# Layer 0's experts on token rows in expert order, with stacked Q and K written interleaved by partition and layer 1's first weights loaded later

## The chip, the cores and the metric

One NeuronCore of a Trainium2 chip runs the kernel in one launch. The metric is the device time in microseconds of one execution; lower is better. The engines named here are PE (TensorE, the matrix engine), DVE (VectorE), ACT (ScalarE), POOL (GpSimd) and SP (SyncE, which only issues DMAs).

## The reference

Two layers act on x of shape 2 x 512 x 256 (1024 tokens, nearly all in float32). Each layer normalises, mixes tokens, and multiplies the result by the silu of a mixture of experts:

```python
xn = _layernorm(x)
s = _L0_attn_ref(xn, ...)           # causal softmax attention, 16 heads of 16
g = _silu(_L0_ffn_ref(xn, ...))     # 8 experts, top 2
x = x + s * g
xn = _layernorm(x)
s = _L1_attn_ref(xn, ...)           # delta-rule recurrence, 16 key heads, 32 value heads of 128
g = _silu(_L1_ffn_ref(xn, ...))     # 2 shared experts and 16 routed ones, top 2
x = x + s * g
```

The part that changes is layer 0's mixture. The reference computes all eight experts for every token and then picks two:

```python
topk_vals, topk_idx = jax.lax.top_k(xf @ router_w.T, 2)
topk_weights = jax.nn.softmax(topk_vals, axis=-1)
gate = _silu(jnp.einsum('nd,edf->enf', xf, w1))      # d = 256, f = 128
value = jnp.einsum('nd,edf->enf', xf, w2)
expert_out = jnp.einsum('enf,efd->end', gate * value, w3)
out = jnp.sum(expert_out[topk_idx, tok] * topk_weights[..., None], axis=1)
```

## The kernel before

All work is cut into parts with labels such as `("p1", b, g, i)`. A planner, `Plan.arrange` (line 128), holds for each part the engines it passes, a cost on each, what it waits for and how many of the eight PSUM banks it takes. It then simulates the engines: of all ready parts it takes the one with the smallest pair (start time divided by `GRAIN`, rank), where the rank is a number from the code that adds the part plus an offset from the table `RANK`, by label and engine. The outcome is one list of labels for each engine, and each engine runs its list strictly in order. A part that waits therefore stops everything that stands behind it on its engine.

Layer 0, with b the batch (0 or 1):

- LayerNorm, products for Q, K (L951) and V (L958), and the router `rt` (L937).
- The stacks. Q and K are split into a high and a low half, stored to the DRAM tensor `spread` (L810) and loaded back three times over as `KS` and `QS` (L820): high, low, high on 48 of each 64 partitions, so that one matmul gives the product in nearly full precision. One load fills 16 adjacent partitions; twelve loads of 256 KB make the stack of one batch. The next loads on SP are `wab`, `rows`, `nwc`, `cw` and the first two blocks of `WK`, all for layer 1.
- `p1` (L995, L1000): 64 score products whose maximum over the row DVE takes (L1531). `tn` (L1008) and `max` put the row maxima into QS by way of DRAM.
- The softmax, 32 steps: `sc` (scores, L1016), exp on ACT (L1872) into one of three buffers `PT`, `mk` (the causal mask on POOL, L2097), and `pv` (product with V, L1026). After four steps `ov` (L1037) spreads the row sums, DVE takes reciprocals (L1555), and `am` on POOL (L2102) multiplies.
- The experts, dense: for each expert e and batch b `exg` and `exv` (both L977, 512 tokens at a time) and four quarters in `exd` (L985), silu on ACT (L1857), the product on DVE (L1509), and an accumulation into `facc` with the gate, zero for tokens that did not choose e (L1521, L1523). w1, w2 and w3 (3 MB) are loaded at the start (L801 to L803).
- `op` (L1045): the output product, bias, the product with `g0` = silu(facc), and the residual. Then `ln1`, the LayerNorm of layer 1, whose transposes wait for all `exg` and `exv`, since `XH` takes the place of `xnT`.

Layer 1 begins with `gt` (L930, gates), then key, query and value convolutions (`ck`, `cq`, `cv`; DVE L1644), the router, `cnt` (L1147 to L1153, how many tokens each expert got) and `places` (on DVE, L1405 to L1458: for each place in expert order, which token stands there). Its routed experts already run on token rows: POOL gathers weights (`rowi`, L2151) and rows (`toki`, L2135) with indirect DMAs, PE transposes 128 x 256 tiles (`sT`, L1169) and multiplies (`su` L1178, `sd` L1186), results go to `rows_out` in DRAM, and POOL gathers them back (`posi`, L2162). They are spread between the 64 units of the recurrence, which fill the rest of the span.

## Time and profile before

| | |
|---|---|
| median of 3 runs | 1399.83 us (1396.74 to 1400.55) |
| the profiled execution | 1396.87 us, its span 1395.1 us |
| PE busy | 1330.6 us, 95% of the span |
| DVE busy | 1127.0 us, 81% |
| ACT busy | 947.3 us, 68% |
| POOL busy | 697.2 us, 50% |
| mean granted clock of PE | 0.98 |

The profile is of one execution. Its own time is 1.77 us more than the span, which runs from its first to its last instruction. Times in the rows below are microseconds from the start of the span. PEclk is the clock that PE was granted, 1.00 being 2.4 GHz and 0.50 being 1.2 GHz. A float32 matmul appears as two records, so a count of 128 stands for 64 matmuls.

### The profile page before, as it was taken

What the parts mean: (1) busy time and instruction counts of PE and PEld (TensorE: products, weight loads), DVE (VectorE), ACT (ScalarE), POOL (GpSimd) and SP (SyncE); (2) the same over time, 40 slices, a digit from 0 to 9 for tenths busy, and PEclk for the clock granted to TensorE, in tenths of its full rate; (3) what the DMA queues carried; (4) which work ended last, traced back from release to release, by engine and by line L of the source; (5) the groups of instructions that cost most, each with busy time, mean ns of one, the idle gap of its engine ahead of it and who ended that gap; (6) DMA issues with size and microseconds to landing.
All of it is one profiled execution on the core that took longest, in us unless ns stands there. A gap on an engine that the chain in (4) does not pass through costs nothing.

```text
span 1395.1 us, 32580 instructions
## 1 busy us (share of the span) xinstructions
PE 1330.6 (95%) x12308; PEld 1088.5 (78%) x12308; DVE 1127.0 (81%) x2294; ACT 947.3 (68%) x2607; POOL 697.2 (50%) x806
## 2 busy tenths in 40 slices
PE   6999999788999999999999999999999998999997
PEld 3544446566888888888988898989888987889896
DVE  4487436889978888879798879797979898978886
ACT  3105752376777768786878787777777776787774
POOL 8012222328744475474655555655646558546431
PEclk9979999889999999999999999999999999999999
DMA  9950001212211121121211311312212113101000
GB/s 323 125 76 1 4 0 46 77 34 69 49 30 32 34 89 33 37 83 42 81 43 32 87 37 37 87 31 79 49 27 80 33 41 116 38 26 33 23 2 32
DMA packets 59508, 76.69 MB, mean 55 GB/s; under 512 B 6200, under 2 KB 46776, under 8 KB 59352
## 3 DMA queue, kind: packets, MB, share of 16 engines
q1 hardware_dynamic: 54616, 60.31, 17.4%
q0 software_dynamic: 4736, 14.29, 3.6%
q8 instruction: 99, 1.62, 0.5%
q14 instruction: 57, 0.47, 0.1%
HBM read 62.92 MB, written 11.67 MB: 53 GB/s over the span
## 4 chain that ended last, share of the span: by engine, by line
PE 62%; DVE 20%; ACT 6%; issue 4%; DMA 3%; POOL 3%; SPq 0%; POOLq 0%; DVEq 0%; ACTq 0%
PE ps L930 11%; PE ps L1313 6%; DVE yv L1644 4%; PE ps L977 4%; PE ps L1266 3%; DMA RC<-crow 3%; PE ps L1295 2%; DVE yk L1644 2%; PE ps L1282 2%; PE ps L1228 2%; PE ps L1218 2%; PE ps L985 2%; PE ps L1231 2%; PE ps L1267 2%; PE ps L1291 2%
## 5 line engine op out<-in xcount | busy, mean ns | idle before, releaser
L1988 ACT ACTIVATE XY<-ps 128x512 f16<-128x512 f32 x384 | 220.8, 598 | 71.5 <-PE ps L1231 70.2
L1734 DVE TENSOR_TENSOR ZL<-ps,cst 128x256 f16<-128x256 f32 x384 | 154.4, 417 | 33.8 <-PE ps L1218 33.0
L1644 DVE SCALAR_TENSOR_TENSOR yv<-ps,cw,yv 128x511 f32<-128x511 f32 (+2 forms) x192 | 143.3, 746 | 7.0 <-ACT yv L1925 2.3
L930 PE MATMUL ps<-XH,WVh 128*128 128x256 f32 (+1 forms) x384 | 133.0, 346 | 1.2 <-ACT hT L1973 1.2
L1313 PE MATMUL ps<-WO,OGT 128*128 128x256 f32 x512 | 126.8, 391 | 2.4 <-DVE OGT L1806 2.2
L930 PE MATMUL ps<-XH,WVl 128*128 128x256 f32 (+1 forms) x384 | 122.6, 319 | 0.0
L930 PE MATMUL ps<-XL,WVh 128*128 128x256 f32 (+1 forms) x384 | 122.4, 319 | 0.0
L2181 POOL TENSOR_TENSOR RC<-RC,dec 128x512 f32<-128x512 f32 x64 | 69.1, 1080 | 95.5 <-DMA RC<-crow 95.4
L1228 PE MATMUL ps<-ZL,XY 128*128 128x64 f16 x1536 | 105.6, 193 | 5.1 <-DVE ZL L1734 4.1
L2021 ACT ACTIVATE sq<-O 128x128 bf16<-128x128 f32 x256 | 79.3, 310 | 38.6 <-DVE O L1793 16.2
L1231 PE MATMUL ps<-XY,ZL 128*128 128x64 f16 x1536 | 105.1, 193 | 0.0
L1218 PEld LDWEIGHTS ps<-XY,LT 128*128 128x128 f16 x1536 | 80.3, 98 | 30.8 <-issue 12.4
L1313 PEld LDWEIGHTS ps<-WO,OGT 128*128 128x128 f32 x512 | 93.4, 192 | 13.6 <-issue 1.6
L1218 PE MATMUL ps<-XY,LT 128*128 128x64 f16 x1536 | 100.6, 193 | 3.2 <-ACT XY L1988 1.8
L1228 PEld LDWEIGHTS ps<-ZL,XY 128*128 128x128 f16 x1536 | 78.6, 98 | 30.2 <-issue 14.0
L2027 ACT ACTIVATE O<-O,small 128x128 f32<-128x128 f32 x256 | 82.3, 409 | 11.3 <-POOL small L2212 11.3
L1295 PEld LDWEIGHTS ps<-De,PT 128*128 128x128 f32 x512 | 74.5, 191 | 8.0 <-ACT De L2012 1.8
L1295 PE MATMUL ps<-De,PT 128*128 128x128 f32 x512 | 78.4, 278 | 1.7 <-ACT De L2012 1.6
L2210 POOL TENSOR_SCALAR small<-small 128x4 f32<-128x4 f32 x64 | 12.4, 194 | 128.9 <-ACT sq L2021 126.5
L2202 POOL TENSOR_TENSOR XY<-LT,cst 128x512 f16<-128x512 f16 x64 | 74.8, 1168 | 4.0 <-DVE W L1755 1.1
L930 PEld LDWEIGHTS ps<-XH,WVl 128*128 128x128 f32 x384 | 72.2, 188 | 5.7
L930 PEld LDWEIGHTS ps<-XH,WVh 128*128 128x128 f32 x384 | 72.6, 189 | 4.6 <-ACT hT L1973 1.5
...
## 6 DMA issues: line engine op xcount, KB each, us to landing
RC<-crow SPq DMA_DIRECT2D x128, 128.0 KB, 4.0
...
```

Source lines behind the costliest of these rows:

```text
L930: m = pe.matmul(o, a, b, start=c + k == 0, stop=c == 1 and k == 2)
L1218: m = pe.matmul(ps[:, bk, 64 * l:64 * l + 64], LT[:, u % 3, l, :], half(xy(u, 0)[:, l, :], k, 0), start=True, stop=True)
L1228: pe.matmul(ps[:, bk, 64 * l:64 * l + 64], y, half(z, k, 0), start=True, stop=True)
L1231: m = pe.matmul(ps[:, bk, 256 + 64 * l:320 + 64 * l], z, half(y, k, 1), start=True, stop=True)
L1295: m = pe.matmul(ps[:, bk, 256 + 128 * v:384 + 128 * v], PT[:, u % 4, 2 * b + v, :], De[:, b, v, :], start=True, stop=True)
L1313: m = pe.matmul(ps[:, bk, 256 * b:256 * b + 256], OGT[:, 2 * b + v, :], WO[:, h % 2, v, :], start=v == 0, stop=v == 1)
L1644: m = dve.scalar_tensor_tensor(out=dst[:, k:512], in0=ps[:, bk, 0:512 - k], scalar=cw[:, h, j, 3 - k:4 - k], in1=dst[:, k:512], op0=ALU.mu ...
L1734: leave(dve.tensor_tensor(half(ZL[:, k - 2], k, 0), p, lv(k), ALU.mult), "a", u, k)
L1988: leave(act.activation(changed(u, k), ps[:, bank("b", u, k), :].rearrange("p (c n t) -> p c n t", c=2, t=1 << (k - 1)), ACT.Copy), "b", u, k)
L2021: act.activation(sq[:, 1, :], O[:, u % 2, l, :], ACT.Square, accum_out=so[:, u % 2, l:l + 1]).then_inc(s_sqo, 1)
L2027: m = act.activation(O[:, u % 2, l, :], O[:, u % 2, l, :], ACT.Copy, scale=ro[:, u % 2, l:l + 1])
L2202: pool.tensor_tensor(xy(u, 1), LT[:, u % 3], spread4(cst[:, C_Y1:C_Y1 + 128]), ALU.mult).then_inc(s_y1, 1)
```

## The change

The dense experts go. For each token its two experts are chosen (`choose`), and the 2048 pairs of token and expert are put into expert order in tiles of 128 rows, so that no tile holds two experts: at most 23 tiles (`TILES0`), in six groups of four (the last has three). `cnt0`, `places` and `slot0` make the tables as layer 1 does, with 8 experts. For each tile POOL gathers 128 x 768 numbers of weights (`sw0`, from `ud0`, in which w1, w2 and w3 are joined by the host) and 128 token rows (`sr0`) from `xn0d`, a copy in DRAM that SP stores between stack 0 and stack 1. A group is transposed (`sT0`), multiplied (`sg0`, `sv0`, `sd0`) and stored (`ss0`) to `rows_out0`. When all are stored, POOL gathers two rows for each token (`cb0`, sixteen gathers), and DVE adds them with their weights into `facc`. Group g's rows wait for the transposes of group g - 1, and its weights for `sd0` of group g - 2.

Besides: the stacks' loads write every third partition instead of 16 adjacent ones; w1, w2 and w3 are not loaded at the start; `wab`, `rows`, `nwc`, `cw` and the first `WK` blocks are loaded after the first `max`, and what POOL makes of them (`spg`, `fWK`) waits for the second; `op` is split into `op` and `om`, of which only `om` waits for the experts; `ln1` no longer waits for them. The table `RANK` has new numbers throughout (80 rows of it are not shown), `GRAIN` and one `DELAY` of the planner change, and so does the order in layer 1.

```diff
-    GRAIN = 0.09700
-    DELAY = {"PE": 0.22, "DVE": 0.18, "ACT": 0.24, "POOL": 0.19, "SP": 0.1, "DMA": 0.1}
+    GRAIN = 0.02000
+    DELAY = {"PE": 0.22, "DVE": 0.18, "ACT": 0.24, "POOL": 0.19, "SP": 0.1, "DMA": 2.0}
...
-    P.add(("tp", 2), -160, ("DVE", 3.0, (("tp", 1), "ACT")))
-    for k in range(16):
-        e, b = divmod(k, 2)
-        rank = -100 + 2 * k
-        old = [(("exd", *divmod(k - 3, 2), q), "PE") for q in range(2)] if k > 2 else []
-        x, y = ("exg", e, b), ("exv", e, b)
-        P.add(x, rank, ("PE", 1.81), ("ACT", 0.62, *old), takes=True, gives=x)
-        P.add(y, rank + 1, ("PE", 1.81), ("DVE", 0.6, (x, "ACT")), takes=True, gives=y)
+    P.add(("tp", 2), -160, ("DVE", 1.5, (("tp", 1), "ACT")))
+    P.add(("xr0",), -900, ("SP", 5.0, (("stack", 0), "SP")))
+    P.add(("cnt0",), -500, ("PE", 3.5, (("tp", 2), "DVE")), ("DVE", 9.0), takes=True, gives=("cnt0",))
+    P.add(("slot0",), -500, ("PE", 1.2, (("cnt0",), "DVE")), ("DVE", 0.2), takes=True, gives=("slot0",))
+    for g in range(GROUPS0):
+        rank = -400 + 6 * g
+        tiles = range(4 * g, 4 * g + tiles_of(g, TILES0))
+        old = [(("sd0", g - 2, q), "PE") for q in range(2)] if g > 1 else []
+        for t in tiles:
+            P.add(("sw0", t), rank, ("POOL", 1.0, (("cnt0",), "DVE"), (("sd0", g - 2, t % 4 // 2), "PE") if g > 1 else (("xr0",), "SP")), ("DMA", 1.9))
+            P.add(("sr0", t), rank, ("POOL", 1.0, (("slot0",), "DVE"), (("sT0", g - 1), "PE") if g else None), ("DMA", 0.8))
+        P.add(("sT0", g), rank, ("PE", 0.88, *[(("sr0", t), "DMA") for t in tiles]),
+              ("ACT", 0.91, (("sv0", g - 1), "PE") if g else None), takes=2, gives=("sT0", g))
+        P.add(("sg0", g), rank + 1, ("PE", 1.85, (("sT0", g), "ACT"), *[(("sw0", t), "DMA") for t in tiles]),
+              ("ACT", 0.62, *old), takes=True, gives=("sg0", g))
+        P.add(("sv0", g), rank + 2, ("PE", 1.85, (("sg0", g), "PE")), ("DVE", 0.6, (("sg0", g), "ACT")), takes=True, gives=("sv0", g))
...
-            P.add(z, rank + 2, ("PE", 0.86, (y, "DVE")), ("DVE", 0.8, (("exd", e - 1, b, q), "DVE") if e else (("tp", 2), "DVE")),
-                  takes=True, gives=z)
+            P.add(("sd0", g, q), rank + 3, ("PE", 0.92, (("sv0", g), "DVE")), ("DVE", 0.6, (("ss0", g - 1), "DMA") if g else None), takes=True, gives=("sd0", g, q))
+        P.add(("ss0", g), rank + 3, ("SP", 0.4, (("sd0", g, 0), "DVE"), (("sd0", g, 1), "DVE")), ("DMA", 2.6))
+    for n in range(NT):
+        P.add(("cb0", n), -400 + n, ("POOL", 2.2, (("ss0", GROUPS0 - 1), "DMA"), (("cb0", n - 4), "DVE") if n > 3 else None),
+              ("DMA", 0.8), ("DVE", 0.8))
     for b in range(2):
-        P.add(("g0", b), -60, ("ACT", 1.7, *[(("exd", 7, b, q), "DVE") for q in range(2)], (("g0", 0), "ACT") if b else None))
+        P.add(("g0", b), -200, ("ACT", 1.7, *[(("cb0", n), "DVE") for n in range(4 * b, 4 * b + 4)]))
 
 
 def plan_softmax0(P):
-    P.add(("stack", 0), -300, ("SP", 20.0))
-    P.add(("stack", 1), -300, ("SP", 26.0, (("stack", 0), "SP")))
+    P.add(("stack", 0), -900, ("SP", 4.0))
+    P.add(("stack", 1), -900, ("SP", 13.0, (("xr0",), "SP")))
...
-              ("DVE", 1.2, (("g0", b), "ACT"), (("op", n - 1), "DVE") if n else None), takes=True, gives=("op", n))
+              ("DVE", 0.34, (("ss0", GROUPS0 - 1), "DMA")), takes=True, gives=("op", n))
+        P.add(("om", n), -90 + 60 * b, ("DVE", 0.8, (("op", n), "DVE"), (("g0", b), "ACT"), (("om", n - 1), "DVE") if n else None))
...
-    experts = [((w, *divmod(k, 2)), "PE") for w in ("exg", "exv") for k in range(16)]
...
-        P.add(("ln1", n), -90 + 60 * b, ("PE", 0.22, (("nr2", b), "DVE"), *experts, old[0]),
+        P.add(("ln1", n), -90 + 60 * b, ("PE", 0.22, (("nr2", b), "DVE"), old[0]),
               ("ACT", 0.4, old[1]), ("DVE", 0.42, old[2]), takes=True, gives=("ln1", n))
-    P.add(("spg",), -100, ("POOL", 1.0))
+    P.add(("spg",), -100, ("POOL", 1.0, (("max", 1), "SP")))
...
-        P.add(("fWK", h), -100, ("POOL", 1.9))
-    end = ("op", NT - 1), "DVE"
+        P.add(("fWK", h), -100, ("POOL", 1.9, (("max", 1), "SP")))
+    end = ("om", NT - 1), "DVE"
...
+                if b == 1:
+                    w.wait_ge(s_xn[0], NT)
+                    sp.dma_start(xn0d.rearrange("(n p) d -> p n d", p=128), st[:]).then_inc(d_xr0, 16)
                 at = slice(512 * b, 512 * b + 512)
                 for q, dst, parts in ((1, KS, (0, 1, 0)), (0, QS, (0, 0, 1))):
                     for k, part in enumerate(parts):
                         src = spread[part, 256 * q:256 * q + 256, at].rearrange("(g r c) n -> r c g n", r=2, c=16)
                         w.wait_ge(d_spread[q, part], 32)
                         for r in range(2):
-                            sp.dma_start(dst[64 * r + 16 * k:64 * r + 16 * k + 16, :, at].bitcast(F32),
+                            sp.dma_start(dst[64 * r + k:64 * r + 48:3, :, at].bitcast(F32),
                                          src[r]).then_inc(d_stack[b], 16)
-            sp.dma_start(wab[:], chunked(A["wab"])).then_inc(d_l1, 16)
-            sp.dma_start(rows[:], A["rows"]).then_inc(d_l1, 16)
-            sp.dma_start(nwc[:], A["nw"]).then_inc(d_l1, 16)
-            sp.dma_start(cw[:].rearrange("p h j k -> p (h j k)"), A["cw"]).then_inc(d_l1, 16)
...
-            fetch(WK, "WK", 0, d_WK)
-            fetch(WK, "WK", 1, d_WK)
...
+                    if b == 0:
+                        sp.dma_start(wab[:], chunked(A["wab"])).then_inc(d_l1, 16)
+                        sp.dma_start(rows[:], A["rows"]).then_inc(d_l1, 16)
+                        sp.dma_start(nwc[:], A["nw"]).then_inc(d_l1, 16)
+                        sp.dma_start(cw[:].rearrange("p h j k -> p (h j k)"), A["cw"]).then_inc(d_l1, 16)
+                        fetch(WK, "WK", 0, d_WK)
+                        fetch(WK, "WK", 1, d_WK)
...
+                elif what == "sd0":
+                    g, q = x[1:]
+                    bk = enter(*x)
+                    w.wait_ge(*done("sv0", g))
+                    for k in range(2 * q, min(2 * q + 2, tiles_of(g, TILES0))):
+                        m = pe.matmul(ps[:, bk, 256 * (k % 2):256 * (k % 2) + 256], hT0[:, g % 2, 128 * k:128 * k + 128],
+                                      weights0[g % 2][k][:, 512:768], start=True, stop=True)
...
+                    for q in range(2):
+                        w.wait_ge(*full("sd0", GROUPS0 - 1, q))
+                    leave(dve.tensor_tensor(st[:, n, :], ps[:, bank(*x), 0:D], bo[:], ALU.add), *x)
+                elif what == "om":
+                    n = x[1]
+                    w.wait_ge(*done("op", n))
                     w.wait_ge(s_g0, n + 1)
-                    leave(dve.tensor_tensor(st[:, n, :], ps[:, bank(*x), 0:D], bo[:], ALU.add), *x)
...
+                elif x[0] == "sr0":
+                    t = x[1]
+                    g, k = divmod(t, 4)
+                    w.wait_ge(*done("slot0"))
+                    if g:
+                        w.wait_ge(*full("sT0", g - 1))
+                    else:
+                        w.wait_ge(d_xr0, 16)
+                    pool.indirect_dma_start(rows0[:, k, :], None, xn0d, bass.IndirectOffsetOnAxis(ap=toki[:, t:t + 1], axis=0)
+                                            ).then_inc(d_in0[k], 16)
+                elif x[0] == "sw0":
+                    t = x[1]
+                    g, k = divmod(t, 4)
+                    w.wait_ge(s_pos[0], 13)
+                    if g > 1:
+                        w.wait_ge(*full("sd0", g - 2, k // 2))
...
+                    pool.indirect_dma_start(weights0[g % 2][k], None, A["ud0"],
+                                            bass.IndirectOffsetOnAxis(ap=rowi[:, t:t + 1], axis=0)).then_inc(d_wt0[g % 2][k], 16)
+                elif x[0] == "cb0":
+                    n = x[1]
+                    w.wait_ge(d_res0, 16 * GROUPS0)
+                    if n > 3:
+                        w.wait_ge(s_cb[0], 2 * n - 6)
+                    else:
+                        for q in range(2):
+                            w.wait_ge(*full("sd0", GROUPS0 - 1, q))
+                    for k in range(2):
+                        pool.indirect_dma_start(wt0[:, n % 4, 256 * k:256 * k + 256], None, rows_out0,
+                                                bass.IndirectOffsetOnAxis(ap=posi[:, k, n:n + 1], axis=0)).then_inc(d_cb0[n % 4], 16)
```

The new order, as each engine's program lists it. First PE, from the router on. Before, behind the router (L937), with L977 and L985 the dense experts and L995 and L1000 the steps of `p1`:

```order
L937 MATMUL ps<-rw,xnT 128x8 x16
L977 MATMUL ps<-xnT,w 128x512 x12
L985 MATMUL ps<-w,hT 128x256 x8
L977 MATMUL ps<-xnT,w 128x512 x4
L995 MATMUL ps<-KS,QS 128x128 x2
L1000 MATMUL ps<-cb 128x128 x2
L995 MATMUL ps<-KS,QS 128x256 x2
L1000 MATMUL ps<-cb 128x128 x2
L995 MATMUL ps<-KS,QS 128x384 x2
```

and now, the router being L973, `p1` L1042 and L1047, `cnt0` L1196 to L1202:

```order
L973 MATMUL ps<-rw,xnT 128x8 x16
L1042 MATMUL ps<-KS,QS 128x128 x2
L1047 MATMUL ps<-cb 128x128 x2
L1042 MATMUL ps<-KS,QS 128x256 x2
L1047 MATMUL ps<-cb 128x128 x2
```

The experts that stood ahead of the first step of `p1` are gone, and nothing stands there now. Behind seven steps of `p1` comes `cnt0`, behind eleven `slot0`, and behind 26 the first group's `sT0`.

Second POOL, from the end of its memsets on. Before, the splits of layer 1's first weights (L2068, L2070), then masks (L2097) and `am` (L2102):

```order
L2068 CAST WKh<-WK 128x512
L2070 TENSOR_TENSOR WKl<-WK,WKh 128x512
L2068 CAST wabh<-wab 128x160
L2070 TENSOR_TENSOR wabl<-wab,wabh 128x160
L2097 AFFINE_SELECT PT<-PT 128x4x128 x8
L2102 TENSOR_TENSOR aT<-OT,rB 128x512
L2097 AFFINE_SELECT PT<-PT 128x4x128 x3
L2102 TENSOR_TENSOR aT<-OT,rB 128x512
L2097 AFFINE_SELECT PT<-PT 128x4x128 x3
```

and now, with the weight gathers L2203, row gathers L2191, masks L2155, `am` L2160 and combine gathers L2214 (from the 25th gather on):

```order
L2203 DMA st<-in_ud,rowi 128x768 x2
L2191 DMA rows<-xn0d,toki 128x256 x4
L2203 DMA wt<-in_ud,rowi 128x768 x2
L2155 AFFINE_SELECT PT<-PT 128x4x128 x3
L2203 DMA wt<-in_ud,rowi 128x768 x2
L2191 DMA rows<-xn0d,toki 128x256 x4
L2203 DMA wt<-in_ud,rowi 128x768 x2
L2155 AFFINE_SELECT PT<-PT 128x4x128 x3
L2203 DMA st<-in_ud,rowi 128x768 x2
L2191 DMA rows<-xn0d,toki 128x256 x3
L2203 DMA wt<-in_ud,rowi 128x768
L2155 AFFINE_SELECT PT<-PT 128x4x128 x2
```
Two masks and an `am` further, POOL's list goes on:

```order
L2155 AFFINE_SELECT PT<-PT 128x4x128 x3
L2160 TENSOR_TENSOR aT<-OT,rB 128x512
L2155 AFFINE_SELECT PT<-PT 128x4x128 x2
L2214 DMA wt<-rows_out,posi 128x256 x16
L2155 AFFINE_SELECT PT<-PT 128x4x128 x3
L2160 TENSOR_TENSOR aT<-OT,rB 128x512
L2126 CAST WKh<-WK 128x512
```

32 gathers stand ahead of the first mask and 14 between masks; the 16 combine gathers stand in one piece behind the thirteenth mask.

Third PE at the end of layer 0. Before, with the last experts (L977, L985), batch 1's `op` L1045, `ln1` L921 and `gt` L930 (all products with V stand ahead of these rows):

```order
L977 MATMUL ps<-xnT,w 128x512 x4
L985 MATMUL ps<-w,hT 128x256 x8
L977 MATMUL ps<-xnT,w 128x512 x2
L1045 MATMUL ps<-wo,aT 128x256 x4
L985 MATMUL ps<-w,hT 128x256 x4
L1045 MATMUL ps<-wo,aT 128x256 x12
L921 MATMUL ps<-cst,st 128x128 x8
L930 MATMUL ps<-XH,wabh 80x512
L930 MATMUL ps<-XL,wabh 80x512
```

and now, with the product with V L1073, `ln1` L957, `gt` and the convolutions L966, `op` L1092:

```order
L1073 MATMUL ps<-PT,V 32x384 x4
L957 MATMUL ps<-cst,st 128x128 x2
L1073 MATMUL ps<-PT,V 32x256 x4
L957 MATMUL ps<-cst,st 128x128 x2
L1073 MATMUL ps<-PT,V 32x128 x4
L957 MATMUL ps<-cst,st 128x128 x4
L1084 MATMUL ps<-OT,cst 128x512
L966 MATMUL ps<-XH,wabh 80x512
L966 MATMUL ps<-XL,wabh 80x512
L966 MATMUL ps<-XH,wabl 80x512
```

Batch 0's `ln1` is spread between the last products with V. Behind `gt`, `ck` and `cq` of batch 0 the list goes on:

```order
L966 MATMUL ps<-XH,WKl 128x512
L966 MATMUL ps<-XH,WKh 128x512
L966 MATMUL ps<-XL,WKh 128x512
L966 MATMUL ps<-XH,WKl 128x512
L1092 MATMUL ps<-wo,aT 128x256 x16
L1141 MATMUL ps<-cst,yk 128x128 x4
L966 MATMUL ps<-XH,WKh 128x512
L966 MATMUL ps<-XL,WKh 128x512
```

`gt`, `ck` and `cq` of batch 0 now stand ahead of batch 1's `op`.

## Rows read from the trace of the kernel before

**Rows 1.** The page: busy us, share of the span, instructions of each engine.

```profile
PE 1330.6 (95%) x12308; PEld 1088.5 (78%) x12308; DVE 1127.0 (81%) x2294; ACT 947.3 (68%) x2607; POOL 697.2 (50%) x806
```

**Rows 2.** Windows: from:to, length, busy us of PE, PEld, DVE, ACT, POOL, PEclk, DMA, GB/s.

```profile
46.00:60.00 14.00, 14.00 (x35) 7.13 (x36) 6.40 (x41) 4.92 (x7) 0.00 (x0) 0.90 1.08 126
75.00:90.00 15.00, 15.00 (x69) 7.37 (x68) 13.60 (x18) 0.00 (x0) 2.53 (x4) 0.50 0.89 123
105.00:215.00 110.00, 108.33 (x621) 49.66 (x622) 57.61 (x69) 67.97 (x92) 29.11 (x39) 1.00 0.02 5
240.00:260.00 20.00, 10.75 (x46) 8.37 (x45) 16.81 (x51) 2.98 (x8) 6.23 (x13) 0.75 0.27 83
300.00:1395.00 1095.00, 1057.81 (x11023) 936.22 (x11022) 936.60 (x1915) 827.02 (x2414) 610.32 (x718) 0.99 0.18 49
```

**Rows 3.** Chain of waits, 30 to 125 us: start us, us, engine, line.

```profile
45.89 11.91 PE ps L977 x24
...
61.26 3.45 PE ps L977 x8
...
106.33 0.44 PE ps L1016 x2
```

**Rows 4.** Chain of waits, 225 to 300 us.

```profile
229.91 3.43 PE ps L977 x8
233.34 3.45 PE ps L985 x16
...
247.89 1.33 DVE small L1569 x4
...
258.34 5.38 PE ps L930 x12
...
294.25 2.40 PE ps L1149 x14
296.65 3.41 PE ps L1153 x16
```

**Rows 5.** Timeline of PE around the last PV product: start us, us, instruction.

```profile
212.08 0.43 PE L1026 MATMUL ps<-PT,V 128*32 128x128 f32 x8
```

**Rows 6.** Groups by line, 40 to 245 us: busy us, mean ns | idle before.

```profile
L977 PE MATMUL ps<-xnT,w 128*128 128x512 f32 x128 | 62.0, 619 | 0.6 <-DVE hT L1509 0.6
L1531 DVE TENSOR_REDUCE Mp<-ps 128x2 f32<-128x256 f32 (+1 forms) x64 | 48.9, 815 | 5.6 <-PE ps L1000 5.2
...
L1555 DVE RECIPROCAL rB<-ps 128x512 f32<-128x512 f32 x8 | 26.9, 3358 | 11.0 <-PE ps L1037 11.0
L1016 PE MATMUL ps<-QS,KS 64*128 64x512 f32 (+3 forms) x128 | 26.5, 411 | 0.4 <-DVE Mp L1531 0.3
...
L1026 PE MATMUL ps<-PT,V 128*32 128x512 f32 (+3 forms) x256 | 23.9, 445 | 0.0
...
L2097 POOL TENSOR_SCALAR_AFFINE_SELECT PT<-PT 128x512 f32<-128x512 f32 x32 | 20.3, 635 | 83.8 <-ACT PT L1872 83.8
...
L2102 POOL TENSOR_TENSOR aT<-OT,rB 128x512 f32<-128x512 f32 x8 | 10.2, 1269 | 4.1 <-DVE rB L1555 4.1
...
L1037 PE MATMUL ps<-OT,cst 128*128 128x512 f32 x16 | 8.6, 616 | 0.8 <-ACT OT L1880 0.8
```

**Rows 7.** One group of layer 1's routed experts, up products (L1178).

```profile
L1178 PE MATMUL ps<-st,wt x12: 275/275/329, 489.9 to 491.1; 128*128 128x128 f32 x12
```

**Rows 8.** Timeline of DVE: first and last instruction of layer 1's `places`.

```profile
304.21 0.28 DVE L1405 SCALAR_TENSOR_TENSOR O<-ps,cst 128x128 f32<-128x128 f32 x1
...
313.24 2.73 DVE L1458 SCALAR_TENSOR_TENSOR O<-cst,small 128x2048 f16<-128x2048 f32 x1
```

**Rows 9.** Timeline of POOL: one weight gather and one row gather of layer 1.

```profile
327.54 0.95 POOL L2151 DMA_INDIRECT wt<-in_ud,rowi  x1 [0.30 <-issue]
...
341.44 0.95 POOL L2135 DMA_INDIRECT st<-xnd,toki  x1 [0.30 <-issue]
```

**Rows 10.** DMA issues: queue, kind, count, median us from issue to landing.

```profile
wt<-in_ud,rowi POOLq DMA_INDIRECT x24, 4.8
```

399 lines of the change are left out of this document (212 added, 187 removed), and 31 rows, old and new, of the table RANK.

## The prediction, made before the changed kernel was run

> **What bounds the kernel now.** I read the page's busy line first: PE works 95% of the span and DVE 81% [rows 1]. A share like that is a mean over stages, so next came the windows by stage [rows 2]. From 300 to the end PE is busy 1057.8 of 1095 us at clock 0.99: layer 1's body has little room, and its matmuls are untouched. In layer 0 PE is also full (108.3 of 110 us from 105 to 215), so matmuls taken out there are worth time only if what is left keeps PE fed. Two places show where it may not. From 75 to 90 us PE is busy all 15 us but at clock 0.50, while DVE is busy 13.6; and from 240 to 260 PE works only 10.75 of 20 us while DVE works 16.8. The chain of waits names the work in order [rows 3, 4]: the dense experts hold PE from 45.89 to 64.71, scores stand on the chain from 106.33 (the first softmax step begins some 2 us before) and the last PV product starts at 212.08 [rows 5]; then come experts (L977, L985) and `op` up to about 241, LayerNorm on DVE, the first layer-1 matmul (`gt`) at 258.34 and layer 1's `cnt` at 294.25. I use that last one as the marker: what comes behind it is, but for its order, as before.
>
> **What is removed.** The groups of lines [rows 6] count 128 records of L977; the code has as many matmuls of L985 (32 parts of two). Late in the stage, at full clock, eight of L977 take 3.43 us and sixteen of L985 take 3.45 [rows 4]: 16 x 3.43 + 8 x 3.45 = 82.5 us of PE. DVE's accumulations go too; DVE is not what ends the waits there, so I give nothing for them.
>
> **What is added on PE.** 23 tiles of 128 rows in 5.75 groups of four. Layer 1's routed experts do the same thing: twelve records of L1178 start within 1.2 us, 0.109 us apart [rows 7]. A group has 16 such records in `sg0`, 16 in `sv0`, 8 transposes and 8 records of 256 columns like L985's (0.216 each): 40 x 0.109 + 8 x 0.216 = 6.1 us, so 35 us for all. `cnt` takes 2.40 + 3.41 us for 16 experts [rows 4]; eight experts have half the columns, so 2.9 to 5.8, I take 4.5; `slot0` 1. Together 40.5, and PE has 42 us less to do.
>
> **What that is worth on the chain.** Five steps, from the start.
>
> Start of `p1`. Before, the experts cover the wait for stack 0; now nothing stands between `rt` and the first `p1`, so p1 starts when stack 0 has landed, from 45.89 on [rows 3]. From 46 to 60 us, while the stacks load, 126 GB/s move [rows 2]; at that rate twelve copies of 256 KB, issued from 31 us on, would land near 56, and this is the late bound. The early one is 46, PE's own order [rows 3]. I take 49, nearer the early end, as each copy now reaches over three times as many partitions. The Trainium skill, page "SBUF — State Buffer", section "Door 1: The DMA port swizzle", speaks on this: which ports a transfer reaches depends on its partitions, and it measures 104 GB/s for sixteen adjacent ones and 189 for 32. By its rule the interleaved sixteen reach the same ports as 32 and the stack lands near 47.6, which makes the sum 1.4 us less than mine; by the row's rate it is 7 more. The row's 126 GB/s lies near the lower figure and so fits the rule; the other half no run shows yet.
>
> First scores. In PE's new order 42 of the 64 p1 steps stand ahead of them. DVE reduces 64 in 48.9 us [rows 6], so 32 us for 42; `places` stands on DVE in between (11.8 us from 304.21 to the end of the row at 313.24 for 16 experts [rows 8]; I take 9), choosing and the first `hT` products 4, rowmax store and load 5: 49 + 50 = 99, and 2 for PE at half clock: 101 (97 to 110), 3 us earlier than now.
>
> Softmax. From there to 212 PE now works almost without a gap. What it must still do from 101 on: scores and PV 26.5 + 23.9 [rows 6], `ov` 8.6 [rows 6], batch 0's `op` 6.9 (four of eight 256-column records, at L985's 0.216), 22 p1 steps at DVE's 0.76 about 17, and 3.75 expert groups 23: 106 us. That alone ends at 207, hardly sooner than 212: most of what is removed had filled PE under the softmax, and it is refilled by p1 steps and groups pushed later. On top come the masks. POOL had only the masks (32 x 0.635 us) and `am` there; now 46 gathers and 16 combine gathers share its queue in order. One gather holds POOL 0.95 us and the next starts 1.25 us after it, for 256 columns of a row as for 512 of a weight [rows 9], so 62 take 77.5 us. By the new order 32 are issued ahead of the first mask: from the finished row table at about 66 (49, seven p1 steps, `cnt0` and the first 5 us of `places`) to 106, about when the first mask is due. Fourteen more lie between masks, and 16 combine gathers stand in one lump, 20 us plus landing, in which no mask passes, while PE has 11 p1 steps (about 8 us) of cover. Stall 0 (all covered) to 25; I take 8, nearer the cover seen in the order. Last PV 101 + 106 + 8 = 215 (203 to 235).
>
> Hand-over. Behind the last PV stand batch 1's `ov` and its copy 1.5 (an estimate from its 0.62 a record), reciprocal 3.36 and `am` 1.27 [rows 6], `op` 6.9, LayerNorm about 10 (247.89 to 258.34 [rows 4]): 24 us, so LayerNorm is done at 239 instead of 258.34, 19 earlier. Batch 0's LayerNorm is now ahead, and its gt, key and query products run under that tail; before, they and their convolutions lay between 258.34 and 294.25. Worth 0 to 17 us; I take 12, because DVE shares them with `op` and LayerNorm. So `cnt` comes 31 us earlier, at 263.
>
> Layer 1. The table of ranks puts its work in another order. PE's idle time from 300 to the end is 37 us [rows 2] and the routed groups move later by some units; nothing shows which way that goes: 0, with 8 either way. The loads moved behind the first rowmax (WK, wab) land by 120, far ahead of the first use. The spg and WK splits now wait for the second max, and POOL has idle time there after the combine lump: nothing, or 2.5 us if the lump is late.
>
> **Sum.** 1396.87 - 31 = 1366 us. PE's account agrees: -42 for the matmuls, -5 of the 9 us idle in 240 to 260, +8 for the lump, +8 for waits on stack, places and half clock in p1. The profiled execution lies 3 us under the median of the three runs, within their spread.
>
> **Rivals.**
> *All of it passes through.* The lump is covered, last PV at 203, the whole 17 us under the tail: -12 -5 -31 = -48, so 1349, and 1341 with a luckier layer 1. For it: PE was the bound, and batch 0's tail is no longer behind every expert. Against: POOL's 77.5 us are in order with the masks.
>
> *POOL's queue makes it slower.* Rows of a group may be gathered only after the group before is transposed, and that transpose stands on PE behind scores whose masks stand behind gathers. If each of five rounds costs all of it, 8 x 1.25 + 4.8 landing [rows 10] + 2, they end at 66 + 84 = 150, the lump at 173, and nineteen softmax steps at the present 3.4 us end at 238: still 8 us faster. It decides at a last PV of 246, that is three softmax-blocking rounds of some 3 us more each; at 255 the time is 1406. Against it: most gathers stand ahead of the first mask. That the gain is just eaten is this with last PV at 246, near 1397.
>
> *The clock falls.* Where PE waits on POOL it may run the following work at the lower level (1.2 GHz), as at 75 to 90 [rows 2]. If half of the 64 us from 101 to the end of the lump did, it would cost 16 us (1382), if all of it 32 (1398). The Trainium skill, page "TensorE: Matmul & The Clock Gate", section "HAM oscillation — how this bites in real kernels", says that waits between bursts of matmuls do this and so speaks against the change; by its rule the time is nearer 1398. The trace bears it out in part: 240 to 260, with gaps, has 0.75, but 75 to 90 has 0.50 with no gap at all.
>
> *The stacks are not faster.* p1 at 56: 7 us more, 1373, inside my main range.
>
> **How the numbers follow.** Forecast (1352 to 1380) 0.60; all passes through 0.18; the clock (1380 to 1398) 0.13, of which 0.03 is no change; POOL's queue 0.09, of which 0.02 no change and 0.07 slower. So faster 0.88, same 0.05, slower 0.07, with 0.3% (4 us) as about what a measurement of this kernel tells from no change. The range leaves out about half of the first rival and half of the last two: 1345 to 1390.
>
> **What would show it.** First p1 at 46 to 50 and over 180 GB/s there; first score near 101; PE gaps ended by POOL's masks around the sixteen combine gathers; last PV at 205 to 225; batch 1's LayerNorm done near 239; `cnt` near 263; from there an equal distance to the end. Wrong if the last PV is past 235, if `cnt` does not follow within 30 us of that LayerNorm, or if the stretch behind `cnt` changes by more than 8 us.

## The result and the profile after

The changed kernel took 1400.84 us (median of 34 runs, 1396.54 to 1405.69), the kernel before 1397.21 us on the same chips (34 runs): a ratio of 1.0024, with a 95% interval of 1.0016 to 1.0032. That is no gain, and a loss inside the 0.3% that the prediction had called no change; the forecast was 1366 us, with a range of 1345 to 1390. The profiled execution took 1403.39 us, its span 1401.6; it lies 2.6 us above the median.

The page's busy line, which answers to [rows 1]:

```profile
PE 1302.3 (93%) x12376; PEld 1090.8 (78%) x12376; DVE 1121.9 (80%) x2267; ACT 943.6 (67%) x2599; POOL 755.5 (54%) x868
```

PE does 28 us less, and the span is 6.5 us longer. The windows by stage, columns as in [rows 2]:

```profile
46.00:60.00 14.00, 5.54 (x26) 2.84 (x26) 6.02 (x36) 0.21 (x1) 0.00 (x0) 0.50 1.07 230
46.00:105.00 59.00, 43.97 (x228) 29.71 (x228) 37.16 (x88) 3.11 (x4) 18.61 (x17) 0.55 0.66 163
75.00:90.00 15.00, 12.50 (x70) 6.16 (x70) 13.91 (x19) 0.00 (x0) 10.64 (x10) 0.50 0.60 181
105.00:215.00 110.00, 92.08 (x620) 55.83 (x618) 61.11 (x80) 58.83 (x79) 66.21 (x77) 0.84 0.45 128
175.00:215.00 40.00, 25.32 (x132) 10.42 (x130) 23.20 (x32) 19.84 (x31) 28.07 (x33) 0.66 0.20 57
240.00:260.00 20.00, 18.75 (x99) 14.25 (x100) 18.63 (x28) 6.36 (x17) 10.25 (x9) 1.00 0.32 107
300.00:1401.00 1101.00, 1058.69 (x10993) 935.71 (x10992) 929.43 (x1910) 824.29 (x2400) 605.63 (x716) 0.99 0.18 49
```

and the kernel before in the two stretches that [rows 2] has not:

```profile
46.00:105.00 59.00, 58.19 (x250) 29.40 (x250) 44.70 (x99) 8.04 (x11) 4.47 (x6) 0.80 0.77 95
175.00:215.00 40.00, 39.05 (x211) 18.98 (x204) 14.67 (x14) 21.99 (x31) 10.10 (x13) 1.00 0.03 8
```

From 46 to 105 PE was busy 58.2 of 59 us and is now busy 44.0, and the granted clock fell from 0.80 to 0.55: work was taken out, and PE now idles there and runs mostly at the lower level. From 175 to 215 it is the same (39.05 busy at 1.00, now 25.32 at 0.66). Behind 300 the rows agree.

The chain of waits shows what the time passes through (L1042 is `p1`, L1198 and L1202 `cnt0`, L1502 the last of `places`, L1211 `slot0`, L1014 and L1024 the first expert group, L1063 a score, L1073 a PV product):

```profile
38.60 15.72 DMA QS<-spread
55.26 0.51 PE ps L1042 x2
...
61.05 2.89 PE ps L1198 x14
63.94 3.43 PE ps L1202 x16
...
74.11 2.20 DVE rows L1502
...
77.50 0.61 PE ps L1211 x16
...
91.45 1.71 PE ps L1014 x8
...
95.16 3.52 PE ps L1024 x16
...
111.55 1.89 DMA rowmax<-MT
113.80 5.24 DMA QS<-rowmax
...
240.69 0.64 PE ps L1073 x8
...
297.28 2.80 PE ps L1198 x14
300.08 3.41 PE ps L1202 x16
```

The first `p1` starts at 54.46, where the stack's landing ends, the first score at 119.2, the last PV at 241.63 and layer 1's `cnt` (the x14 row) at 297.28. Before, the last two were 212.08 [rows 5] and 294.25 [rows 4]. So two things cancel: from the last PV to `cnt`, where dense experts had stood [rows 4], it takes 55.7 us instead of 82.2, and the last PV comes 29.6 us later.

What PE waits for, first from 40 to 125 us, then from 125 to 250 (us in all, times, longest):

```profile
PE ps L1042 <- DMA QS<-spread: 8.7, 1, 8.7
PE ps L1211 <- DVE Mp L1578: 6.6, 1, 6.6
PE ps L1063 <- DMA QS<-rowmax: 1.6, 1, 1.6
```

```profile
PE ps L1063 <- DMA QS<-rowmax: 7.5, 1, 7.5
PE ps L1063 <- ACT PT L1930: 2.7, 3, 1.7
PE ps L1073 <- POOL PT L2155: 2.6, 3, 1.4
PE ps L1042 <- DVE Mp L1578: 2.3, 1, 2.3
```

In the same stretches of the kernel before no wait of PE was longer than 0.6 us. The stack, the tables (`slot0` stands behind `places`) and the maxima of batch 1, stored at 188.71 (before at 143.13), are the three new ones. POOL's masks, where the prediction expected the loss, hold PE for 2.6 us.

Last DVE's groups by line, from the first `p1` to the store of the first row maxima (54 to 111.6 after, 46 to 98.5 before; busy us, mean ns, idle before and what ended it):

```profile
L1578 DVE TENSOR_REDUCE Mp<-ps 128x2 f32<-128x256 f32 (+3 forms) x36 | 28.3, 820 | 14.8 <-PE ps L1047 14.4
```

```profile
L1531 DVE TENSOR_REDUCE Mp<-ps 128x2 f32<-128x256 f32 (+3 forms) x36 | 27.5, 817 | 1.1 <-PE ps L1000 0.8
```

The same 36 reductions of `p1` take as long. Of the 14.4 us of waiting, 7.1 lie ahead of the first reduction, while the stack lands; 7.3 lie between the reductions, where 0.8 had lain. DVE waits for PE at two more places of this stretch, 5.4 us for `cnt0` (L1202) and 1.7 for the first expert group (L1024). The longest of these in its timeline, with the wait in brackets:

```profile
55.30 0.42 DVE L1578 TENSOR_REDUCE Mp<-ps 128x2 f32<-128x256 f32 x1 [7.10 <-PE ps L1047]
67.39 0.23 DVE L1448 SCALAR_TENSOR_TENSOR wt<-ps,cst 128x64 f32<-128x64 f32 x1 [5.44 <-PE ps L1202]
94.14 2.28 DVE L1578 TENSOR_REDUCE Mp<-ps 128x2 f32<-128x768 f32 x2 [1.96 <-PE ps L1047]
99.45 0.42 DVE L1578 TENSOR_REDUCE Mp<-ps 128x2 f32<-128x256 f32 x1 [3.03 <-PE ps L1047]
101.54 0.69 DVE L1557 TENSOR_TENSOR hT<-hT,ps 128x512 f32<-128x512 f32 x1 [1.66 <-PE ps L1024]
```

So between its first reduction and the store of the maxima DVE waits 7.3 + 5.4 + 1.7 = 14.4 us for PE. In the kernel before it is 3.5 us between the same points (0.8 for `p1`, 2.7 for the experts).

### The profile page after: what moved, and what is told of

Read it like the earlier page. It is cut to its first block, busy times and chain, and to the rows that moved or that the text cites. A ratio compares the mean times of both kernels' runs of the same rounds, so it can differ in the third digit from the quotient of the medians.

```text
span 1401.6 us, 32674 instructions
## 1 busy us (share of the span) xinstructions
PE 1302.3 (93%) x12376; PEld 1090.8 (78%) x12376; DVE 1121.9 (80%) x2267; ACT 943.6 (67%) x2599; POOL 755.5 (54%) x868
## 4 chain that ended last, share of the span: by engine, by line
PE 56%; DVE 15%; ACT 9%; DMA 8%; POOL 6%; issue 4%; SPq 1%; DVEq 0%; POOLq 0%; ACTq 0%
PE ps L966 11%; PE ps L1364 5%; DMA RC<-crow 4%; PE ps L1333 3%; DVE yv L1695 3%; PE ps L1346 3%; PE ps L1317 2%; PE ps L1342 2%; PE ps L1279 2%; PE ps L1269 2%; PE ps L1282 2%; PE ps L1318 2%; PE ps L1159 1%; ACT XY L2046 1%; PE ps L1042 1%
## 5 line engine op out<-in xcount | busy, mean ns | idle before, releaser
L966 PE MATMUL ps<-XH,WVh 128*128 128x256 f32 (+1 forms) x384 | 133.0, 346 | 0.1
L966 PE MATMUL ps<-XH,WVl 128*128 128x256 f32 (+1 forms) x384 | 122.6, 319 | 0.0
L966 PE MATMUL ps<-XL,WVh 128*128 128x256 f32 (+1 forms) x384 | 122.4, 319 | 0.0
L1279 PEld LDWEIGHTS ps<-ZL,XY 128*128 128x128 f16 x1536 | 81.8, 98 | 40.2 <-issue 19.5
L2085 ACT ACTIVATE O<-O,small 128x128 f32<-128x128 f32 x256 | 82.5, 410 | 16.8 <-POOL small L2303 16.8
L2284 POOL CAST MHi<-M 128x512 f16<-128x512 f32 x64 | 39.1, 612 | 96.0 <-DVE M L1766 95.7
L2301 POOL TENSOR_SCALAR small<-small 128x4 f32<-128x4 f32 x64 | 12.4, 194 | 134.0 <-ACT sq L2079 131.3
L1695 DVE SCALAR_TENSOR_TENSOR yk<-ps,cw,yk 128x511 f32<-128x511 f32 (+2 forms) x96 | 71.7, 747 | 12.2 <-ACT yk L1983 9.9
```

Source lines behind the costliest of these rows:

```text
L966: m = pe.matmul(o, a, b, start=c + k == 0, stop=c == 1 and k == 2)
L1279: pe.matmul(ps[:, bk, 64 * l:64 * l + 64], y, half(z, k, 0), start=True, stop=True)
L1695: m = dve.scalar_tensor_tensor(out=dst[:, k:512], in0=ps[:, bk, 0:512 - k], scalar=cw[:, h, j, 3 - k:4 - k], in1=dst[:, k:512], op0=ALU.mu ...
L2085: m = act.activation(O[:, u % 2, l, :], O[:, u % 2, l, :], ACT.Copy, scale=ro[:, u % 2, l:l + 1])
```

## The experiments

My theory was that PE's work in layer 0 had been cover: with it gone, the end is set by the start of `p1`, by tables and row maxima that arrive late, and by PE at the lower clock. Rivals were POOL's queue, the clock alone, sharing of the DMA engines, and PE's own work still being the bound. Ratios are to the kernel before on the same chip; beside them the changed kernel's is 1.0024. No run has the new order with the dense experts or the old order with token rows, so what the new order costs by itself is not shown.

### adjacent: the stacks of the changed kernel in 16 adjacent partitions again

```diff
-dst[64 * r + k:64 * r + 48:3, :, at]
+dst[64 * r + 16 * k:64 * r + 16 * k + 16, :, at]
```

> The changed kernel with the stacks written to 16 adjacent partitions again. Theory A (the start of layer 0 sets the result: p1 waits for stack 0, which landed 8.7 us after PE was free): stack 0 lands some 8 to 10 us later, the first score moves from 119 to about 128, and the time grows by about 8 us to 1.008 of the kernel before. Theory B (POOL's queue of gathers and masks paces the softmax): the later start is absorbed, within 2 us of the changed kernel (1.0024 of the kernel before). If the interleaving does nothing for the loads, stack 0 lands within 1 us of 54.4 and nothing changes.

Measured: 1406.71 us, 1.0063 (1.0042 to 1.0083). PE waits 15.3 us for the stack, not 8.7, and `p1` starts at 61.1.

```profile
46.00:60.00 14.00, 0.00 (x0) 0.00 (x0) 2.17 (x27) 0.21 (x1) 0.00 (x0) 0.50 1.06 125
```

That is 125 GB/s, near the 126 of before [rows 2], against 230 in the changed kernel with the DMA engines equally full (1.06, 1.07). But the 230 are not stack 0's alone: in the changed kernel the store of `xn0d` and stack 1 fall into the same stretch. From 38 to 46 us, here, in the changed kernel and in held (below), where only stack 0 is in the queue:

```profile
38.00:46.00 8.00, 7.82 (x43) 5.34 (x41) 2.22 (x4) 0.00 (x0) 0.00 (x0) 0.98 1.07 122
38.00:46.00 8.00, 7.75 (x42) 5.50 (x40) 2.29 (x4) 0.00 (x0) 0.00 (x0) 0.94 1.07 146
38.00:46.00 8.00, 8.00 (x44) 5.37 (x42) 2.41 (x4) 0.00 (x0) 0.00 (x0) 1.00 1.08 162
```

`p1` starts 6.7 us later than in the changed kernel and the first score 3.8 us later (123.0); by the ratios the interleaving is worth some 5 us here. The Trainium skill, page "SBUF — State Buffer", section "Door 1: The DMA port swizzle", has 104 GB/s for sixteen adjacent partitions and 189 for 32. The direction agrees; the gain of stack 0's own loads is smaller (1.82 by its figures, 1.33 here, 162 against 122).

### dense_interleaved: the kernel before with interleaved stacks

The reverse edit of the same line in the kernel before.

> The kernel before with only the stacks' partitions interleaved. Theory A: the loads end sooner (the last of stack 1 near 70 instead of 87 us), but the dense experts covered the wait for stack 0, so the time stays within 3 us of the kernel before (0.998 to 1.001). If the p1 stage was held by the loads of stack 1, up to 8 us faster.

Measured: 1398.21 us, 0.9995 (0.9984 to 1.0007). The loads run at 193 GB/s from 46 to 60, not 126 (a ratio of 1.53), and it is worth nothing: there the dense experts covered the loading. A wait has a price only where nothing covers it.

### held: `xn0d` and stack 1 wait until stack 0 has landed

```diff
                 if b == 1:
                     w.wait_ge(s_xn[0], NT)
+                    w.wait_ge(d_stack[0], 192)
                     sp.dma_start(xn0d.rearrange("(n p) d -> p n d", p=128), st[:]).then_inc(d_xr0, 16)
```

> The changed kernel with the store of the token rows and the loads of stack 1 held until stack 0 has landed. Theory A with shared DMA engines: stack 0 lands near 47 to 49 instead of 54.4, the first score comes 4 to 6 us earlier, and the time falls by about 4 us (to the kernel before, 1.000), unless stack 1 comes too late for its p1 steps. Theory B: no change beyond 2 us.

Measured: 1399.02 us, 1.0004 (0.9991 to 1.0017). PE still waits 9.0 us for the stack and starts `p1` at 55.2, so sharing is not why stack 0 lands late. The first maxima are stored at 109.62, 1.9 us sooner than in the trace of the changed kernel. That is within the scatter of single executions: half_combine and pulled_half, whose edits come later, have them at 109.51 and 109.72, and traces with an unedited start have the first score anywhere from 117.0 to 119.2. `xn0d` lands in 5.6 us, not 18.2; why the run is some 3 us better is not traced further.

### half_combine: eight combine gathers in place of sixteen

```diff
-                    for k in range(2):
+                    for k in range(1):
                         pool.indirect_dma_start(wt0[:, n % 4, 256 * k:256 * k + 256], None, rows_out0,
```

DVE, whose lines of the edit are not printed here, uses the first row twice.

> The changed kernel with eight combine gathers on POOL instead of sixteen: each token's second row is not gathered and the first is used twice, so the output is not the reference's. Theory A: PE's wait around 195 us ends with batch 1's row maxima, not with a mask, so the time stays within 2 us of the changed kernel. Theory B: the lump of combine gathers holds the masks, and 8 x 1.25 = 10 us come back: 1391.

Measured: 1401.4 us, 1.0025 (1.0009 to 1.0042). POOL issues eight gathers less, but those that are left wait for DVE, so the lump shrinks from 20.0 to 16.8 us. The mask behind it comes 6.1 us sooner (188.8, not 194.9), and nothing moves: the lump is not what the time hangs on. The gathers of the expert groups were left as they were; in the waits above PE waits for none of them.

### pulled_spread and pulled_half: batch 1's `p1` earlier

Both put the last 15 `p1` steps of batch 1 ahead, among the expert groups 3 to 5 (counted from 0). pulled_spread also spreads the combine gathers between masks, on POOL (the lists of the other engines are not printed):

```diff
+ORDER1['POOL'][62:83] = [('mk', 0, 3, 1), ('cb0', 1), ('mk', 0, 3, 2), ('cb0', 2), ('mk', 0, 3, 3), ('am', 0, 2), ('cb0', 3), ('mk', 1, 0, 0), ('cb0', 4), ('mk', 1, 0, 1), ('cb0', 5), ('mk', 1, 0, 2), ('cb0', 6), ('am', 0, 3), ('mk', 1, 0, 3), ('cb0', 7), ('fWK', 0), ('mk', 1, 1, 0), ('fWK', 1), ('mk', 1, 1, 1), ('spg',)]
```

> The changed kernel with the last fifteen p1 steps of batch 1 spread among the expert groups 3 to 5 instead of behind them, so that its row maxima go out sooner, and with the combine gathers placed one by one between masks. Theory A (PE waits near 195 us for batch 1's row maxima, idle about 15 us from 175 to 210 and then at half clock): maxima stored near 175 instead of 189, last PV at 230 instead of 242, 8 to 12 us faster than the changed kernel: 1390. If that wait only covers another one (POOL, ACT's exps, PE work that has to be done anyway), less than 3 us.

pulled_half leaves POOL's order and has the eight gathers of half_combine:

> Two waits taken away at once: batch 1's last p1 steps spread among expert groups 3 to 5 (in the changed kernel's order otherwise), and eight combine gathers instead of sixteen (each token's second row is left out and the first used twice, so the output is not the reference's). Each alone won nothing. If the two cover each other (maxima of batch 1 and POOL's lump both end near 195): 6 to 10 us faster than the changed kernel, about 1392. If a third thing paces the softmax (ACT, PE at half clock): within 3 us of it.

Measured: pulled_spread 1403.49 us, 1.0046 (1.0029 to 1.0062); pulled_half 1399.46 us, 1.0004 (0.9991 to 1.0017). The maxima of batch 1 are stored at 179.54 and 177.29, some 10 us sooner, and the wait of 7.5 us for them goes. PE's waits of pulled_spread from 125 to 250:

```profile
PE ps L1069 <- ACT PT L1936: 6.3, 6, 3.2
PE ps L1079 <- POOL PT L2161: 5.4, 3, 2.9
```

and the two largest of pulled_half:

```profile
PE ps L1077 <- POOL PT L2159: 6.6, 4, 4.1
PE ps L1067 <- ACT PT L1934: 3.7, 7, 1.2
```

In the changed kernel ACT and POOL hold PE in that stretch for 2.7 and 2.6 us. The p1 steps had been PE's cover while ACT and POOL worked; pulled away, they uncover those. No run takes the wait for the maxima away alone, as one also spreads the gathers and the other halves them. Set against half_combine (1.0025), pulled_half gains 0.0021, some 3 us of the 7.5, at the edge of the intervals. So the wait was the last of several, and taking it away passes on less than half. Whether the lump adds to it is not shown, as the two runs differ in POOL's order too.

### fill_wait, filled and all_fill: the clock held up by idle matmuls

fill_wait lets PE multiply to no use while it waits for the stack; filled has 18 such matmuls and one of 256 columns ahead of each `p1` of batch 0; all_fill is filled with pulled_spread and early_places (below).

```diff
+                    for _ in range(9 if x == ("p1", 0, 0, 0) else 0):
+                        pe.matmul(ps[:, bk, :], xnT[:, 0, 0:128], xnT[:, 0, 0:512], start=True, stop=True)
```

> The changed kernel with nine idle matmuls of 512 columns in the wait for stack 0 only (7.7 us at full clock, so that nothing is pushed back; the fill before had twice the work that I had reckoned, as a 512-column record takes 0.43 us). Clock theory: cnt0 and the first ten p1 steps run at 1.00, first score 3 to 5 us earlier, time 2 to 4 us less than the changed kernel. Else within 2 us.

> The changed kernel with idle work for PE: 18 matmuls of 512 columns in the wait for stack 0 and one of 256 columns ahead of each p1 step of batch 0, into banks that p1 overwrites. PE has 16 us more to do at full clock. Theory A with the clock as part of it (from 46 to 100 us PE ran at 0.50, and paid twice for cnt0, the transposes and the first expert groups): the clock stays at 1.00, the first score comes 8 to 12 us earlier (107 to 111) and the time falls by 4 to 8 us, below the kernel before. If the clock is not what costs: the added work makes p1 longer, first score at 125 or later, 4 us or more slower than the changed kernel.

> All three together: idle work on PE, places early, batch 1's p1 steps earlier with the combine gathers between masks. Theory A: first score near 103, last PV near 215, 20 us faster than the changed kernel: about 1380. If the softmax or layer 1 gives it back, over 1390.

Measured: fill_wait 1401.48 us, 1.0027 (1.0015 to 1.0039); filled 1417.28 us, 1.0157 (1.0128 to 1.0187); all_fill 1411.32 us, 1.0102 (1.0085 to 1.0119). The fillers do raise the clock: in filled, from 55 to 70 and from 70 to 100,

```profile
55.00:70.00 15.00, 15.00 (x62) 7.34 (x61) 5.00 (x11) 0.00 (x0) 0.00 (x0) 1.00 1.06 221
70.00:100.00 30.00, 27.37 (x148) 16.24 (x146) 21.31 (x39) 0.00 (x0) 13.89 (x12) 0.72 0.42 128
```

but PE then carries them: a float32 matmul is two records, so filled held more idle work than I had meant, and its first score comes at 129.4. all_fill has 1.00 from 70 to 100 with PE busy all the time, and the first score at 128.9. fill_wait, with fillers in the wait alone, has clock 0.69 from 46 to 75 and is no faster: first score at 117.1, within the scatter, with the `places` wait (6.6 us) and the maxima of batch 1 (7.6) unchanged. But its higher mean comes from the fillers and the seven steps behind them. At `cnt0`, from 60.6 on, it runs as slowly as the changed kernel; the same fourteen records in fill_wait, then in filled:

```profile
61.08 3.10 PE L1200 MATMUL ps<-gate,cst 128*128 128x56 f32 x14
70.15 1.68 PE L1202 MATMUL ps<-gate,cst 128*128 128x56 f32 x14
```

So the lower clock has a price (1.4 us on these records alone), but no run keeps the clock up without putting work in the way, and its share of the loss stays open.

### early_places and early_held: the start of layer 0 put in order

early_places puts `cnt0` and `places` ahead of the first `p1`, where PE waits for the stack anyway, and `slot0` behind three steps. early_held is that with the edit of held. PE's list (DVE's and the banks are not printed):

```diff
+ORDER1['PE'][1:14] = [('cnt0',), ('p1', 0, 0, 0), ('p1', 0, 0, 1), ('p1', 0, 0, 2), ('slot0',), ('p1', 0, 0, 3), ('p1', 0, 1, 0), ('p1', 0, 1, 1), ('p1', 0, 1, 2), ('p1', 0, 1, 3), ('p1', 0, 2, 0), ('p1', 0, 2, 1), ('p1', 0, 2, 2)]
```

> The changed kernel with the choice, cnt0 and places ahead of the first p1 step, where PE and DVE wait for stack 0 anyway, and slot0 behind three steps. Theory A: the 6.6 us in which PE waits for places in the middle of p1 go, and cnt0's 6.8 us at half clock move under the wait for the stack; but p1's reductions start after places. First score 4 to 8 us earlier (111 to 115), 3 to 5 us faster than the changed kernel. If DVE is what paces p1, places only moves and nothing is won (within 2 us).

> The choice, cnt0 and places ahead of p1, and the token rows' store and stack 1 held until stack 0 has landed: the two changes that each took 3 to 4 us off. If they add: 6 to 8 us less than the changed kernel, 1391 to 1394, 0.3% faster than the kernel before. If both only moved the same wait: 1397.

Measured: early_places 1397.66 us, 0.9995 (0.9982 to 1.0009); early_held 1394.8 us, 0.9975 (0.9963 to 0.9986), so a version 0.25% faster than the kernel before and 0.5% faster than the changed one. In early_held the first score is at 112.3, the last PV at 230.5. PE from the end of the router on, and DVE's reductions from 46 to 105:

```profile
50.01 0.66 PE L1201 MATMUL ps<-gate,cst 128*128 128x64 f32 x2 [3.94 <-DVE gate L1416]
50.46 3.10 PE L1203 MATMUL ps<-gate,cst 128*128 128x56 f32 x14
53.41 3.56 PE L1207 MATMUL ps<-gate,cst 128*128 128x8 f32 x16
56.90 0.47 PE L1047 MATMUL ps<-KS,QS 64*128 64x128 f32 x2
```

```profile
L1583 DVE TENSOR_REDUCE Mp<-ps 128x2 f32<-128x256 f32 (+3 forms) x36 | 28.5, 821 | 5.8 <-PE ps L1052 5.2
```

`cnt0` takes the place of the wait for the stack. Between its first reduction and the store DVE waits for PE 5.2 us at `p1` and 1.5 at the expert group, 6.7 in place of 14.4. PE's wait of 6.6 us for `places` stays, behind three steps of `p1`. By the ratios the whole is 7 us faster than the changed kernel. The trace is of the fastest of twelve executions (1389.79 us, 5 under the median): in it the first score comes 6.9 us sooner than in the changed kernel's trace (4.7 us sooner than the earliest trace with an unedited start), the last PV 11.1 and the end 13.6. So what is gained at the start isn't lost behind it; how much of the rest is due to the edit, and how much of the 7 us to held's part of it, these traces don't show.

### thin_experts: the kernel before with bf16 experts

The experts' matmuls (L977 and L985) take 34.8 us of PE in place of 96.0, without gathers, tables or another order.

```diff
-wt[:, c, e, :], xnT[:, c, 512 * b:512 * b + 512],
+wt[:, c, e, :].bitcast(BF16)[:, 1::2], xnT[:, c, 512 * b:512 * b + 512].bitcast(BF16)[:, 1::2],
...
-hT0[:, (2 * e + b) % 3, 128 * n:128 * n + 128], w3[:, e, :],
+hT0[:, (2 * e + b) % 3, 128 * n:128 * n + 128].bitcast(BF16)[:, 1::2], w3[:, e, :].bitcast(BF16)[:, 1::2],
```

> The kernel before with layer 0's dense experts multiplied in bfloat16 from the upper halves of the same float32 numbers (one pass instead of four per matmul, the same number of instructions, the same work on ACT, DVE and POOL; rounded results). It takes some 60 us of PE work out of layer 0 and adds nothing. Theory A2 (the stage from 46 to 104 us is held by the stack's landing, DVE and PE at half clock, and the softmax by its own chain, so that most of the experts' PE work was filler): at most 30 us faster, and the first score still after 97. If PE's work was the bound as forecast: 50 us or more faster (1347).

Measured: 1380.67 us, 0.9878 (0.9846 to 0.991), with `p1` at 55.8, first score at 97.0, last PV at 206.2. Two windows:

```profile
75.00:120.00 45.00, 44.97 (x210) 19.45 (x208) 31.11 (x44) 12.98 (x17) 8.93 (x13) 0.50 0.02 6
215.00:250.00 35.00, 21.97 (x87) 14.21 (x88) 29.55 (x78) 6.72 (x16) 13.76 (x21) 0.76 0.19 61
```

Taking most of the work out and paying nothing for it gives 17 us in the order of the kernel before: 61 us of the experts' time go, and PE's busy time falls by 35 (1295.5 us after 1330.6), as what is left runs slower. What it would give in another order no run shows. PE is then busy all the time from 75 to 120, at 0.50, and behind that it has gaps. The last PV comes only 6 us sooner.

### thin_rows and early_thin: the same in the changed kernel and in early_held

```diff
-weights0[g % 2][k][:, k0:k0 + 128], XS0[:, c, 128 * k:128 * k + 128],
+weights0[g % 2][k][:, k0:k0 + 128].bitcast(BF16)[:, 1::2], XS0[:, c, 128 * k:128 * k + 128].bitcast(BF16)[:, 1::2],
```

and likewise in `sd0`.

> The changed kernel with the token-row experts' matmuls reading only the upper 16 bits of their float32 operands (bf16, one pass in place of four), so the experts' result is rounded more coarsely; every wait and every gather stays. Some 18 to 25 us of PE work go. If PE's work still paced layer 0 after the change, last PV and cnt come 15 us or more earlier (about 1385). My theory, that start of p1, row maxima and the softmax's hand-overs pace it while PE has gaps, gives 0 to 6 us (1395 to 1401), with more of the same waits on PE.

> The same coarser expert products in the kernel with the token table ahead of the first p1 and with stack 1 held back. The theory that PE's work is not the bound gives that kernel's time again, 0 to 6 us less (1388 to 1395); the rival that PE's work binds again once the start is earlier gives 1375 or less.

Measured: thin_rows 1398.85 us, 1.0004 (0.9989 to 1.0019); early_thin 1392.88 us, 0.9961 (0.9949 to 0.9973). Both are 2 to 3 us faster than the kernel that they were made of (by the ratios, 0.0020 and 0.0014), not 15. In thin_rows:

```profile
105.00:215.00 110.00, 87.88 (x557) 43.55 (x555) 62.90 (x82) 60.51 (x84) 65.21 (x77) 0.72 0.41 118
```

The groups' matmuls take 15.5 us of PE, not 39.8, but the clock is 0.72 where the changed kernel had 0.84, and PE's busy time falls by 12 us only (1290.3 after 1302.3). So taking work out of the expert groups doesn't shorten layer 0 by more than some 3 us. What it would do at an unchanged clock isn't shown.

## Why the prediction was wrong

The sum against the profiled execution: forecast 1366, measured 1403.39, so 37.4 us to account for.

| step | forecast | measured | difference |
|---|---|---|---|
| first `p1` | 49 | 54.5 | +5.5 |
| from there to the first score | 52 | 64.7 | +12.7 |
| from there to the last PV | 114 | 122.5 | +8.5 |
| from there to `cnt` | 48 | 55.6 | +7.6 |
| from `cnt` to the end | 1103 | 1106.1 | +3.1 |

**Start of `p1`.** Right in kind (it starts as the stack lands) and in its range (46 to 57), but near the late end: the last of the loads was issued at 38.60 and landed 15.72 us later. The 230 GB/s of 46 to 60 pass the 180 asked for, but stack 0's own loads went at less: 146 GB/s from 38 to 46 and 178 from 46 to 50, and in held, with nothing else in the queue, 162 and 177. So the interleaving gained less than my 49 took it for. Sharing is not the cause, as held shows; what limits the rate stays open.

**First scores: this is the step that failed.** "DVE reduces 64 in 48.9 us, so 32 us for 42" took DVE as the pacer of `p1` and PE's other work there as hidden beside it. DVE's own terms came out near the forecast: the reductions 28.3 us (36 of them, not 42, stand ahead of the store), `places` 8.9, the rest 4.7; store and load took 7.6, not 5. The term that failed is PE: my sum gave it 2 us for half clock, and DVE waits 14.4 us for it; the difference is 12.4 of the 12.7 us. `cnt0` holds PE for 6.9 us, and DVE waits 5.4 of them. The first expert group takes `p1`'s place at 0.50 clock (3.52 us for sixteen records of L1024 that I had priced at 0.109 each), and DVE waits 2.0, 3.0 and 1.7 us around it. PE in its turn waits 6.6 us for `places`. From 46 to 105 the mean clock is 0.55. In the kernel before, the waits were 3.5 us. early_places and early_held take part of them away, and the time follows by 4 and 7 us.

**Softmax.** The account took PE as working almost without a gap, 106 us: from 105 to 215 it is idle for 17.9 of 110 us, and the last PV at 241.6 is past the 235 that was to be the sign of a wrong forecast. Its largest single wait, 7.5 us, is for batch 1's row maxima, a store and load that I had counted for batch 0 alone; I had called batch 1's p1 steps cover for POOL's lump and never asked when their result was due. But pulled_spread and pulled_half show that other waits lie behind this one, for ACT (6.3 and 3.7 us) and POOL (5.4 and 6.6), so the 8.5 us have no single owner. The stall at the masks, for which I had 8 us, is 2.6.

**Hand-over.** Batch 1's LayerNorm is done at 276.0 (the last XL is written then), 34 us behind the last PV, not 24, because DVE runs batch 0's convolutions in between; `cnt` follows 21 us later, not 24. Together 7.6 us too few; the work did pass under the tail, as forecast, from 240 to 260 (PE 18.75 of 20 us busy, before 10.75 [rows 2]). This is where the forecast saw its gain, and of the 34 us that it had between the last PV and `cnt` (82 before, 48 forecast) 26.5 came; the loss lies ahead of the last PV.

**Layer 1.** From `cnt` to the end 3.1 us more, inside the 8 either way.

**The rivals.** POOL's queue: its prices were right (0.95 us a gather), its place wrong; half_combine speaks against the lump as the cause, and PE waits for none of the groups' gathers. The clock: it did fall, in the `p1` stretch and from 175 to 215, and it is the nearest of the rivals. That its price (up to 1398) comes near the measured time is luck: it had the clock fall from the first score to the end of the lump, and there (101 to 196) the mean is 0.89. What the clock costs by itself the filler runs don't separate. "All of it passes through" was the opposite of what happened; in thin_experts, with most of the experts' work gone and nothing paid for it, 17 us pass and not 48.

**PE's account.** 42 us less were forecast and 28 came, and of those none reached the end. Both sides of the sum were too small by about as much: the dense experts had taken 96.0 us, not 82.5, and the groups, `cnt0` and `slot0` take some 54, not 40.5. The missing 14 us lie in instructions that were not changed: `p1` takes 54.4 us of PE where it took 49.9, the rest is not traced. That none of it reached the end is the mistake of kind. PE was 95% busy before, and I read this as the bound in layer 0; but with 61 us of it gone thin_experts is only 17 us faster, so much of that work either filled waits of a chain through loads, DVE, ACT and POOL, or comes back as slower work at the lower clock. The runs don't separate the two.
